# A two-attention, eight-expert token tower on one core: gather order, the last batch's buffers, and constant matrix products in four waits

## The chip, the core and the metric

The kernel is one program on one core of one Trainium2 chip. The metric is the device time of an execution in microseconds (us): the median of the timed runs. One further execution was profiled, and all views and rows of this text come from that one. Engines are named as the profile names them: PE is TensorE's matmul side and PEld its weight loads, DVE is VectorE, ACT is ScalarE, POOL is GpSimd, SP is SyncE, which here only issues DMAs.

## What is computed

The input is 4 x 512 token ids. One layer of a language model follows, in float32, with width D = 256:

```
h = table[ids] + bias                       # table is 50257 x 256
h = h + linear_attention(layernorm(h))      # 16 heads, key width 8, value width 16
h = h + ffn(layernorm(h))                   # softmax attention, then a mixture of experts

linear attention, per head:  state = state * exp(g_t) + k_t v_t^T ;  o_t = (q_t / sqrt(8)) state
                             g_t = log_sigmoid(x Wgk1 Wgk2 + b) / 16
                             out = (o * rsqrt(mean(o*o) + eps) * gnw * silu(x Wg)) Wo
ffn:  y = x + causal_softmax_attention(rmsnorm(x))          # 16 heads of 16, rotary
      y = y + sum over the top 2 of 8 experts of w * (silu(n Wgate) * (n Wup)) Wdown   # hidden 704
```

## The kernel before, in words

The program has a short opening and then four stages, each a block in which every engine has its own instruction stream. Engines wait for each other on semaphores inside a block, and all of them meet at its end.

**Opening.** SP loads the constants and the linear attention's weights, and POOL gathers the embedding rows of the first batch: a batch is 4 tiles of 128 tokens, and each tile is one indirect DMA (`gather_tokens`, line 1998).

**Linear attention** (`linear_attention`, lines 156 to 832). The four batches are software-pipelined, and in each engine's stream the order is written out by hand. Ahead of the loop over batches stand the first batch's layernorm, projections and exponentials, and the second batch's layernorm and transposes. In pass p the engines work on the scores, states and results of batch p, on the projections of batch p+1, and on the normalising and output product of batch p-1.

- POOL computes the layernorm's factors (`deviations`), gathers the other 12 tiles, adds the embedding's bias to a batch (`add_bias`, line 242), prepares `qi` (`carried_queries`) and subtracts halves of expert weights (`low_half`, line 236). It works in program order: before the change it issues all twelve gathers, then `add_bias(1)`, then `deviations(1)`.
- DVE runs `moments` (line 656), `layernorm` (line 673), `gate_bias` (line 678), `decay_sums`, `queries_and_keys` (lines 701 to 716), `queries_by_head` (line 721), `gate` (line 731), the masking of scores (`masked`, line 740), the states, `normalise` (lines 757 and 760) and `add_outputs` (line 766). Ahead of the loop its order is `decay_sums(0)`, `moments(1)`, `queries_and_keys(0)`, `queries_by_head(0)`, the two gates of batch 0, `layernorm(1)`.
- PE runs `transposes` (line 430), projections (line 435), `scores` (line 514), `outer` (line 527), `weighted` (line 542), `carried` (line 552), `mean_squares` (line 567) and `outputs` (line 578). Ahead of the loop come `transposes(1)`, then `scores(0, 0)`, `keys_up(0)`; the loop begins with the decay gate of batch 1.
- ACT copies PSUM out, takes the exponentials and splits expert weights (`high_half`, lines 347 and 351, four for each pass, each followed by a `low_half` on POOL). At a batch's end it copies the result (`results_out`, line 359), squares it (`squares`, line 366), takes the logarithm of the mean squares (line 372) and the exponential that gives one over the root (line 377).
- SP issues eight loads for the softmax attention (lines 2005 to 2010) and sixteen of raw expert weights, 352 KB each (line 2015), from the first moment of the block.

Results of all batches go through the same two buffers `oS` and `ogT`. So `results_out(b)` waits until batch b-1 is normalised, and `squares(b)` until the output product of b-1 has read `ogT`:

```
eng.wait_ge(sem["og"], b * KC)      # results_out, line 357
eng.wait_ge(sem["yp"], b * 2)       # squares, line 363
```

Scores use PSUM banks 0 to 3, results banks 4 and 5, and projections, mean squares and output products share banks 6 and 7.

**Softmax attention** (`softmax_attention`, from line 837). After the last batch's output projection (line 1242) DVE and ACT add it, form the root mean square and write `n2`. PE then transposes `n2` (line 1259) and multiplies it by the router's weights (line 1266).

**Routing** (`routing`). DVE finds the top two experts and the place of each token in a list of 39 tiles of 128 tokens. PE multiplies 32 pairs of one-hot matrices in four groups of eight (line 1687), each group after DVE has written its part. Meanwhile ACT, POOL and DVE split the down weights into halves (line 1567 is DVE's share).

**Experts** (`experts`). 39 tiles, each of one expert. POOL gathers the tokens of a tile (line 1750). PE transposes them (line 1791, `load`), runs 24 gate and up products (line 1824), transposes the hidden values (line 1835) and runs the down product of the tile before (line 1802). The first three tiles are written out, the next ones run in a loop.

## Time and profile before

| | us |
|---|---|
| median of 3 runs | 805.83 (805.03 to 806.21) |
| the profiled execution's own time | 805.98 |
| its span in the trace | 804.2 |
| opening | 0 to 12.9 |
| linear attention | 12.9 to 200.0 |
| softmax attention | 200.3 to 500.2 |
| routing | 500.5 to 539.5 |
| experts | 539.7 to the end |

| engine | busy us (share of the span) |
|---|---|
| PE | 629.3 (78%) |
| PEld | 419.1 (52%) |
| DVE | 457.0 (57%) |
| POOL | 376.7 (47%) |
| ACT | 349.5 (43%) |

PE's mean granted clock is 0.915 of the full 2.4 GHz. The shares of busy time are averages over stages with different limits, so each change has to be read in its own stage. A float32 product stands in the trace as two PE instructions; a float32 transpose as one.

### The profile page before, as it was taken

How to read it: one execution, taken by the hardware profiler on the slowest of the kernel's cores; microseconds unless marked ns; L12 is line 12 of the kernel's file. 1: busy time of each engine (PE TensorE's matmuls, PEld its weight loads, DVE VectorE, ACT ScalarE, POOL GpSimd, SP SyncE). 2: the span in 40 equal slices, each digit the busy share in tenths (PEclk: the TensorE clock that was granted, in tenths of full speed). 3: DMA queues.
4: the chain of work that ended last, by engine and by line, in shares of the span. 5: the costliest groups of instructions: out<-in, count | busy, mean ns of one | idle time of the engine just before them, and what ended most of it. 6: DMA issues, size and time to landing. Idle time of an engine off the chain costs nothing. (4 is left out here: it accounts for less than half of the span.)

```text
span 804.2 us, 15844 instructions
## 1 busy us (share of the span) xinstructions
PE 629.3 (78%) x5565; PEld 419.1 (52%) x5566; DVE 457.0 (57%) x855; ACT 349.5 (43%) x650; POOL 376.7 (47%) x420
## 2 busy tenths in 40 slices
PE   0859799986648778878878775008999999999995
PEld 0435465654324444545445434005777777777774
DVE  2377698873685576577384423873444444444442
ACT  1424557544326556546555552643333333333331
POOL 2722432230580863936639200473555555555552
PEclk9979899997868998999998987558999999999999
DMA  7900000000220020030011022630222222222222
GB/s 191 363 1 1 1 2 2 1 1 1 72 72 3 2 74 2 2 106 28 2 27 55 28 72 74 150 93 22 46 46 39 39 39 42 44 45 39 39 39 27
DMA packets 32610, 38.81 MB, mean 48 GB/s; under 512 B 8256, under 2 KB 26448, under 8 KB 32560
## 3 DMA queue, kind: packets, MB, share of 16 engines
q1 hardware_dynamic: 23056, 25.78, 10.4%
q0 software_dynamic: 9504, 12.35, 8.7%
q8 instruction: 33, 0.54, 0.3%
q14 instruction: 17, 0.14, 0.1%
HBM read 28.59 MB, written 9.45 MB: 47 GB/s over the span
## 5 line engine op out<-in xcount | busy, mean ns | idle before, releaser
L1824 PE MATMUL psum<-w_gate_up,scratch 128*128 x936 | 147.9, 315 | 1.1 <-DVE scratch L1874 1.0
L1426 DVE TENSOR_REDUCE scratch<-psum 128x2 f16<-128x768 f32 (+3 forms) x88 | 93.8, 1126 | 42.8 <-PE psum L1177 42.6
L1824 PEld LDWEIGHTS psum<-w_gate_up,scratch 128*128 128x128 f16 x936 | 91.2, 98 | 48.9 <-issue 3.0
L1039 ACT ACTIVATE scratch<-psum 128x1024 f32<-128x1024 f32 (+1 forms) x96 | 85.1, 886 | 37.4 <-PE psum L1204 36.6
L1802 PE MATMUL psum<-scratch 128*128 x663 | 78.9, 273 | 2.2 <-DVE scratch L1902 2.2
L1755 POOL DMA_INDIRECT scratch<-weights,pick x39 | 37.0, 950 | 86.9 <-DVE scratch L1884 86.3
L1893 DVE SCALAR_TENSOR_TENSOR scratch<-psum,scratch 128x352 f32<-128x352 f32 x78 | 40.9, 525 | 64.3 <-ACT scratch L1857 64.3
L1857 ACT ACTIVATE scratch<-psum 128x352 f32<-128x352 f32 x78 | 36.1, 463 | 91.1 <-PE psum L1824 91.1
L236 POOL TENSOR_TENSOR w_gate_up<-w_gate_up 128x704 f16<-128x704 f32 x16 | 26.0, 1623 | 99.0 <-ACT w_gate_up L351 99.0
L1779 POOL DMA_INDIRECT out_y<-scratch,target x39 | 63.2, 1621 | 17.9 <-issue 11.3
L1802 PEld LDWEIGHTS psum<-scratch 128*128 128x128 f16 x663 | 64.8, 98 | 9.7 <-issue 2.5
L923 POOL TENSOR_TENSOR scratch<-scratch 128x256 f32<-128x256 f32 x32 | 23.2, 724 | 96.7 <-DVE scratch L1416 96.7
L1865 ACT ACTIVATE scratch<-psum 128x640 f16<-128x640 f32 x39 | 27.4, 703 | 77.0 <-PE psum L1835 77.0
L1196 PE MATMUL psum<-scratch 64*128 64x512 f16 (+3 forms) x256 | 36.5, 325 | 30.9 <-ACT scratch L1039 27.8
L1900 DVE TENSOR_TENSOR scratch<-psum,scratch 128x640 f16<-128x640 f32 x39 | 32.2, 825 | 38.5 <-ACT scratch L1866 38.5
L1218 PE MATMUL psum<-scratch 128*32 128x256 f32 (+3 forms) x512 | 48.0, 471 | 0.0
L1750 POOL DMA_INDIRECT scratch<-tokens,source x39 | 38.5, 988 | 18.6 <-issue 11.3
L740 DVE TENSOR_TENSOR scratch<-psum,const 128x512 f32<-128x512 f32 x64 | 39.7, 682 | 10.6 <-PE psum L514 10.5
L1170 PE MATMUL psum<-scratch 64*128 64x128 f16 (+3 forms) x256 | 32.1, 309 | 15.2 <-DVE scratch L1426 15.1
L1139 PE MATMUL psum<-scratch 128*128 128x384 f16 x192 | 40.3, 356 | 4.4 <-DVE scratch L1401 2.9
L1023 ACT ACTIVATE scratch<-psum 128x512 f16<-128x512 f16 x64 | 34.9, 603 | 16.6 <-PE psum L1152 16.2
L1884 DVE TENSOR_SCALAR scratch<-psum,scratch 128x256 f32<-128x256 f32 x39 | 18.9, 484 | 33.2 <-PE psum L1802 33.2
(227 smaller groups left out, 1246.9 us busy)
## 6 DMA issues: line engine op xcount, KB each, us to landing
w_gate_up<-in_wg SPq DMA_DIRECT2D x16, 352.0 KB, 9.3
w_gate_up<-in_wu SPq DMA_DIRECT2D x16, 352.0 KB, 4.4
n<-in_wd SPq DMA_DIRECT2D x40, 128.0 KB, 2.3
tokens<-n SPq DMA_DIRECT2D x4, 512.0 KB, 3.8
out_y<-h SPq DMA_DIRECT2D x4, 512.0 KB, 4.8
n<-in_wd SPq DMA_DIRECT2D x16, 64.0 KB, 2.3
scratch<-tokens,source POOLq DMA_INDIRECT x39, 2.8
scratch<-weights,pick POOLq DMA_INDIRECT x39, 2.3
```

The costliest lines, as they stand in the source:

```text
L740: eng.tensor_tensor(att[:, g, :, :], ps[:, g, :].rearrange("p (j n) -> p j n", j=HPG), spread(c("upto"), 1, HPG), ALU.mult).then_inc(sem[" ...
L1039: eng.activation(pT[:, g // 2 % 2, 2 * i:2 * i + 2, 0:w], ps[:, slot:slot + 2, 0:w], ACT.Exp)\
L1139: m = eng.matmul(ps[:, project_bank(v, t), 0:3 * UH * HD], n1T[:, k, i, t * P:(t + 1) * P], w[:, k, j, :, v % 2, :], start=k == 0 and i == ...
L1196: eng.matmul(ps[:, bank + r, at:at + T - kt * P], kT[half_rows(r), u % 2, a, kt * P:(kt + 1) * P], qT[half_rows(r), u % 2, a, kt * P:T], s ...
L1218: m = eng.matmul(ps[32 * j:32 * j + 32, OUT, kt * P:T], va[:, u % 3, kt, h * (HD + 1):h * (HD + 1) + 32], pT[:, level % 2, j, at:at + T - ...
L1426: eng.tensor_reduce(mxn[:, :, a0:a0 + n, t], of_heads, AX.X, ALU.max, negate=True).then_inc(sem["mx"], 1)
L1750: eng.indirect_dma_start(out=xin[:, j % 2, :], out_offset=None, in_=s.tokens, in_offset=bass.IndirectOffsetOnAxis(ap=s.source[:, j:j + 1], ...
L1755: eng.indirect_dma_start(out=share[:, j % 2:j % 2 + 1], out_offset=None, in_=s.weights, in_offset=bass.IndirectOffsetOnAxis(ap=s.pick[:, j ...
L1779: eng.indirect_dma_start(out=s.out, out_offset=bass.IndirectOffsetOnAxis(ap=s.target[:, j:j + 1], axis=0), in_=y[:, j % 2, :], in_offset=N ...
L1802: m = eng.matmul(ps[:, 7, 0:D], hT[:, a, q, :], s.wd[:, bass.ds(e * len(HC) + q, 1), b, :].rearrange("p a n -> p (a n)"), start=q == 0 and ...
L1824: m = eng.matmul(ps[:, 2 * u + which, 0:HH], xT[:, r, a, k, :], w[:, bass.ds(e * KC + k, 1), b, u * HH:(u + 1) * HH] .rearrange("p a n -> ...
L1893: eng.scalar_tensor_tensor(half, ps[:, 2 * u + 1, 0:HH], 1 / W_SCALE, half, ALU.mult, ALU.mult)\
```

## The change

1. POOL gathers only the second batch's four tiles before `add_bias(1)` and `deviations(1)`; the last eight gathers come after these two and ahead of `carried_queries(0)`. SP waits for the second batch's rows before it issues anything in the linear attention's block. On DVE `layernorm(1)` goes ahead of the gates of batch 0, and on PE `scores(0, 0)` goes ahead of `transposes(1)`.
2. The last batch gets its own buffers: `last_oS` instead of `oS`, and the buffer `th` (made one tile of two halves) instead of `ogT`; its mean squares go to the scores' banks 0 and 1. `results_out` of the last batch waits for no other batch, and `squares` waits only for the last gates. PE runs `mean_squares(B-1)` ahead of `outputs(B-2)`. ACT puts the last two `high_half` calls at its end, and DVE puts `first_normalised` ahead of the last but one `add_outputs`.
3. `keep_busy` issues n products of two constants, 128 x 128 by 128 x 128 in float32, whose result nobody reads. It is called at four places: 12 ahead of the last batch's output product, 14 ahead of the last transposes of `n2`, 6, 3 and 4 after the first three groups of routing's one-hot products and 9 after the last, and 9 ahead of the first tile of the experts.

```
+def keep_busy(eng, s, bank, n):
+    for _ in range(n):
+        eng.matmul(s.psum[:, bank, 0:P], s.const("ident"), s.const("upto"), start=True, stop=True)
...
-    th = ar.take(T), ar.take(T)
+    th = ar.take(KC, T)
...
+    last_oS = more.take(KC, T)
+    oS_of = lambda b: last_oS if b + 1 == B else oS
+    ogT_of = lambda b: th if b + 1 == B else ogT
...
-    SP, MSQ, Y, Y_LAST = 6, (7, 6), (7, 6), (4, 5)
+    SP, Y, Y_LAST = 6, (7, 6), (4, 5)
+    msq_bank = lambda b, k: k if b + 1 == B else 7 - k
...
         deviations(0)
-        s.gather_tokens(eng, range(TT, NT))
+        s.gather_tokens(eng, range(TT, 2 * TT))
         add_bias(1)
         deviations(1)
+        s.gather_tokens(eng, range(2 * TT, NT))
         carried_queries(0)
...
     @block.sync
     def _(eng):
+        eng.wait_ge(s.rows_in[1], 16 * TT)
         s.load_attention_weights(eng)
...
         def results_out(b):
             eng.wait_ge(sem["oT"], b + 1)
-            if b:
+            if 0 < b < B - 1:
                 eng.wait_ge(sem["og"], b * KC)
...
         def squares(b):
-            if b:
+            if b + 1 == B:
+                eng.wait_ge(sem["sg"], B * KC)
+            elif b:
                 eng.wait_ge(sem["yp"], b * 2)
...
             high_half(4 * p + 1)
-            high_half(4 * p + 2)
+            if pre:
+                high_half(4 * p + 2)
             results_out(p)
-            high_half(4 * p + 3)
             if pre:
+                high_half(4 * p + 3)
...
         log_squares(B - 1)
         one_over_rms(B - 1)
+        high_half(X * KC - 2)
+        high_half(X * KC - 1)
...
         def mean_squares(b, k):
             eng.wait_ge(sem["sq"], b * KC + k + 1)
-            if b + 1 == B:
-                eng.wait_ge(sem["h"], (b - 1) * 2 + k + 1)
...
+        scores(0, 0)
         transposes(1, 1)
         transposes(1, 0)
-        scores(0, 0)
         keys_up(0)
...
             carried(p, 3)
+            if not pre:
+                mean_squares(p, 0)
+                mean_squares(p, 1)
             if post:
                 outputs(p - 1, 0)
                 outputs(p - 1, 1)
...
-        for k in range(KC):
-            mean_squares(B - 1, k)
+        keep_busy(eng, s, 2, 12)
         outputs(B - 1, 0)
         outputs(B - 1, 1)
...
         queries_by_head(0)
+        layernorm(1)
         gate(0, 0)
         gate(0, 1)
-        layernorm(1)
...
+            if not pre:
+                first_normalised()
             if post:
                 add_outputs(p - 1, 0)
                 add_outputs(p - 1, 1)
...
-            else:
-                first_normalised()
...
         last_output_projection(1)
+        keep_busy(eng, s, S_BANK, 14)
         n2_up(B - 1, 0, LAST_OUT)
...
             m = eng.matmul(ps[:, 2 + n // NT, 0:XT], in_row[:, n, :], in_tile[:, n, :],
                            start=n % NT == 0, stop=n % NT == NT - 1)
+            if n % 8 == 7:
+                keep_busy(eng, s, 7, (6, 3, 4, 0)[n // 8])
         m.then_inc(sem["src"], 1)
+        keep_busy(eng, s, 7, 9)
...
             if first:
+                keep_busy(eng, s, 7, 9)
                 load(0, 1)
```

## Rows read from the trace of the kernel before

**Rows 1.** Chain that ended last, two pieces: start us, length us, what
```profile
545.07 5.51 PE psum L1824 x24
...
552.57 3.75 PE psum L1824 x24
```

**Rows 2.** Timeline, start: start, length, engine, line, operation, [idle before <- releaser]
```profile
24.78 0.94 POOL L1998 DMA_INDIRECT h<-in_table,ids  x1 [0.30 <-issue]
...
36.40 2.38 POOL L242 TENSOR_TENSOR h<-h,n 128x1024 f32<-128x1024 f32 x1
...
36.81 0.61 ACT L320 ACTIVATE scratch<-scratch 128x512 f32<-128x512 f32 x1
...
38.81 1.41 DVE L656 BATCH_NORM_STATS2 scratch<-h 128x6 f32<-128x256 f32 x4 [3.70 <-POOL h L242]
...
40.60 0.69 DVE L701 SCALAR_TENSOR_TENSOR scratch<-psum,scratch 128x512 f32<-128x512 f32 x1
...
43.37 2.30 DVE L716 TENSOR_TENSOR scratch<-scratch 128x4 f32<-128x4 f32 x1
45.70 1.67 DVE L721 TENSOR_SCALAR w_gate_up<-scratch,n 128x512 f32<-128x512 f32 x4
...
49.05 2.21 PE L430 MATMUL psum<-const,scratch 128*128 128x128 f32 x8 [9.62 <-DVE scratch L673]
...
51.18 2.09 PE L514 MATMUL psum<-w_gate_up 32*128 32x256 f32 x16
...
53.81 1.88 PE L435 MATMUL psum<-scratch 128*128 128x512 f32 x4
...
55.74 0.75 DVE L678 TENSOR_SCALAR scratch<-psum,bgk 128x512 f32<-128x512 f32 x1
...
72.23 0.16 DVE L716 TENSOR_TENSOR scratch<-scratch 128x4 f32<-128x4 f32 x1
```

**Rows 3.** DMA view, 0 to 60 us: issue, count, median us to landing
```profile
h<-in_table,ids POOLq DMA_INDIRECT x16, 5.8
```

**Rows 4.** Windows, L578: us, PE busy, PEld busy, PEclk, DMA share, GB/s
```profile
149.50:153.40 3.90, 3.72 (x16) 2.96 (x16) 1.00 0.00 0
179.90:185.50 5.60, 5.41 (x16) 4.20 (x16) 0.70 0.00 0
```

**Rows 5.** Timeline, end of the linear attention
```profile
176.56 0.71 PE L552 MATMUL psum<-scratch 128*128 128x128 f32 x4
176.64 1.89 DVE L760 TENSOR_TENSOR scratch<-scratch 128x512 f32<-128x512 f32 x1
...
180.01 1.09 ACT L359 ACTIVATE scratch<-psum 128x512 f32<-128x512 f32 x2 [5.08 <-DVE scratch L760]
...
185.41 1.15 ACT L366 ACTIVATE scratch<-scratch 128x512 f32<-128x512 f32 x2 [2.82 <-PE psum L578]
...
190.45 1.15 ACT L377 ACTIVATE scratch<-scratch 128x512 f32<-128x512 f32 x2
...
199.31 0.69 DVE L766 TENSOR_TENSOR h<-h,psum 128x512 f32<-128x512 f32 x1 [1.04 <-PE psum L578]
```

**Rows 6.** Windows, router products L1266, columns as in rows 4
```profile
480.50:482.40 1.90, 1.79 (x16) 1.82 (x16) 1.00 0.67 189
496.30:499.90 3.60, 3.55 (x16) 3.48 (x16) 0.50 0.53 183
```

**Rows 7.** Timeline, end of the softmax attention, routing, first tile of the experts
```profile
486.95 1.99 PE L1242 MATMUL psum<-wo,scratch 128*128 128x256 f32 x8 [0.69 <-ACT scratch L1058]
...
493.04 2.52 PE L1259 MATMUL psum<-const,n 128*128 128x128 f32 x8 [4.09 <-DVE n L1457]
...
535.45 0.45 PE L1687 MATMUL psum<-wqkv,scratch 128*128 128x39 f16 x8 [1.29 <-DVE scratch L1630]
...
538.15 1.30 DVE L1567 SCALAR_TENSOR_TENSOR scratch<-n,scratch 128x512 f16<-128x512 f32 x2
...
543.34 0.69 PE L1791 MATMUL psum<-const,scratch 128*128 128x128 f32 x2 [7.45 <-DMA scratch<-tokens,source]
```

More of the change, by code:

```diff
@@ L153, in after, with keep_busy @@
         self.eng.wait_ge(self.sem, self.n)
+def keep_busy(eng, s, bank, n):
+    for _ in range(n):
+        eng.matmul(s.psum[:, bank, 0:P], s.const("ident"), s.const("upto"), start=True, stop=True)
 def linear_attention(nc, ctx, s):
@@ L191, in linear_attention @@
     vz = more.take(2, TT, H // 2, 4, DV)
+    last_oS = more.take(KC, T)
+    oS_of = lambda b: last_oS if b + 1 == B else oS
+    ogT_of = lambda b: th if b + 1 == B else ogT
     ps, c = s.psum, s.const
@@ L416, in _ @@
         one_over_rms(B - 1)
+        high_half(X * KC - 2)
+        high_half(X * KC - 1)
     @block.tensor
```

66 lines of the change are left out of this document (39 added, 27 removed).

## The prediction

> **What bounds the kernel now.** I read the chain that ended last first. It lies in the experts alone, where PE works without a break from its second tile on: 24 gate and up products take 5.51 us in the first tile and 3.75 in the second [rows 1]. The engines meet at each stage's end, so a stage that ends earlier moves all later ones with it. The stages therefore have to be read one by one, in the timeline around each edited place, with the granted clock from the windows beside it. What counts there is which wait ends last.
>
> **Start of the linear attention, from 24 to 56 us.** DVE stands idle for 3.70 us, until 38.81, because the second batch's `moments` wait for POOL's bias add, 36.40 to 38.78, which stands behind all twelve gathers. The work queued behind it on DVE (L701) was otherwise ready when ACT's exponentials ended at 37.42, and starts at 40.60. Then L716, four numbers wide, takes 2.30 us beside another bias add of POOL, and 0.16 where nothing stands beside it. Only then come `queries_by_head` (1.67 from 45.70), layernorm, transposes at 49.05, scores at 51.18, and the decay gate from 53.81, which releases `gate_bias` at 55.74 [rows 2].
>
> The change, worked out on the same clock:
> - The fourth of the twelve gathers is issued at 24.78 [rows 2]. With the median 5.8 us to landing [rows 3] the rows are there at 30.6, and the bias add (2.38) ends at 33.0. DVE is free at 35.11 (38.81 less 3.70). So `moments(1)` is no longer held: two microseconds are to spare. It takes 1.79 (38.81 to 40.60) and ends at 36.9.
> - L701 then waits only for ACT, 37.42. From L701 to L716 it took 2.77, so L716 starts at 40.2. POOL's bias add is elsewhere by then, but it issues gathers, a neighbour that no row here shows; between 0.16 and 2.30 I take 0.2, since there is no tensor operation beside it. `queries_by_head` ends at 42.1.
> - PE: scores (51.18 to about 53.2, 2.0) are now first and run to 44.1, during which DVE does the layernorm. Transposes take 2.2 and the copy of the last half 0.7, so batch 1's input is there at 47.0. `keys_up` takes 0.6, as between 53.2 and 53.81, and the decay gate 1.88: `gate_bias(1)` starts at 49.7 instead of 55.74, **6.0 us earlier**. With the decay gate at half clock 1.9 less, with all at full clock some 1.3 more: 4.1 to 7.3. I take 5.9.
> - What is moved behind: eight gathers, 1.25 each (the twelve fill 20.8 to 36.4), now stand on POOL between `deviations(1)`, about 38.3, and `carried_queries(0)`, which ends at 49.5. Its reader, the states' product of tile 1, comes on PE after the decay gate (49.6), so it isn't late. The third batch's bias add ends at 52, and its `moments` stand on DVE behind `gate_bias(1)` and two rounds of masking.
> - SP's 24 loads start at 30.6 at the latest instead of 12.9. That is 17.7 us later. The first user of raw weights is ACT's `high_half(0)`, behind three activations of batch 1's gate, so at about 54. Before, all loads and gathers were over by 40, 27 us after their start; even all of them from 30.6 would end at 58, and the first four of sixteen chunks are enough. I cost it at nothing.
>
> **End of the linear attention, 176 to 200 us.** `carried(3,3)` ends at 177.27. But ACT stands 5.08 us until 180.01, for batch 2 to be normalised; then squares wait 2.82 more, until 185.41, for the output products of batch 2; Exp ends at 191.60, and the last add at 200.0 [rows 5]. The eight output products (sixteen instructions) take 5.41 at a granted clock of 0.70, and 3.72 at 1.00 [rows 4].
> - Results are copied from 177.3 (1.09) and squared (1.15): 179.5. One `high_half` is gone from before them, and its POOL half no longer meets `normalise`, where L760 took 1.89; so `normalise(2)` ends 1.2 earlier, at 178.7.
> - Mean squares: two 512-column products of the form of L435, 1.88 [rows 2], from 179.0 to 180.9. `outputs(2)` follow at 3.72: 184.6. DVE adds the second half by 185.3; `first_normalised` fits ahead of that.
> - From the end of the squares to the end of Exp it took 5.04 (186.56 to 191.60): now 184.6. `normalise(3)` starts at 185.3 behind the add and took 2.9 between the Exp and the outputs; a `low_half` beside it may cost up to 1.1, I put 0.5: 188.7.
> - Twelve constant products: the router's eight take 1.79 at clock 1.00 and 3.55 at 0.50 [rows 6], that is 0.22 and 0.44 each, with 8 columns and the same weight load. The output products, 256 columns, take 3.72/8 = 0.47. Between these I take 0.24, nearest to the weight load: 2.9 us, 184.6 to 187.5, hidden behind `normalise`.
> - `outputs(3)`: 3.72 and the add 0.69: 193.2 instead of 200.0, **6.8 us**. I take 6.7. If PE's pause of 1.7 us ahead of the squares still lets the clock fall, mean squares and part of `outputs(2)` take twice as long: 4.3.
>
> **End of the softmax attention.** PE pauses from 488.94 to 493.04 [rows 7], and the router's products then run at 0.50 [rows 6]. Fourteen constant products take 3.4, to 492.3, so they are hidden; at 0.47 each they would end at 495.5 and cost 2.5. The router gains 1.76, the transposes' tail 0.35: **2.1**.
> The products ahead are of the kind that ran at full clock; behind them come eight transposes fed by DVE, then a gap, then the router. No row shows whether transposes keep the clock. The Trainium skill, page "TensorE: Matmul & The Clock Gate", section "Part 4: PE-mode transpose", says that transposes don't bring in the full clock as products do. By that rule the clock could fall ahead of the router, which is the second rival below.
>
> **Routing and the first tile.** The fourth group waits 1.29 us for DVE [rows 7]. Four constant products take 1.0 at full clock and 1.8 at half: 0 to 0.5 late. The nine behind it end at 538.1 or 539.9; DVE ends at 539.45 [rows 7]: 0 to 0.5. I take 0 for both, since by then PE has worked for seven microseconds with short gaps. The nine ahead of the first tile run from about 540.4 to 542.6, or at half clock to 544.4, while the rows arrive at 543.34. The gain at full clock is 5.51 - 3.75 = 1.76 [rows 1], plus 0.3 at the transposes: 2.1. At half clock it is that less a delay of 1.1 or more: 0.9. PE's pause before is 2.3 to 2.6 us, near the 2.7 us (177.27 to 179.97) after which the clock was found fallen, so I take **1.3**.
>
> **Sum.** 5.9 + 6.7 + 2.1 + 1.3 = 16.0. The span goes from 804.2 to 788.2, and with the 1.8 around it (805.98 less 804.2) to 790.0. The profiled execution lies 0.15 above the median of 805.83, which changes nothing here.
>
> **The rivals.**
> 1. *The constant products come too late or run at half clock.* For it: the pauses of 1.7 and 2.5 us that stay, and a clock that fell after 2.7. Start 5.9, end 4.3, router 0.4, first tile 0.8: 11.4, 794.6 us.
> 2. *The clock falls at the transposes,* as the rule above has it, worked out: 496.30 to 499.90 stays at 0.50, which gives back the router's 1.76. 791.8 us. Against it: only some 2 us of PE's work there is transposes.
> 3. *The start's gain is taken by a wait further on,* such as L716-like collisions of DVE with POOL's third bias add, now at 50 to 52, or `carried_queries(0)` behind eight gathers. 10.1 left: 795.9 us.
> 4. *Slower: the third batch's rows.* Gathers 5 to 12 are now issued beside SP's 7 MB. If their rows came later than about 60 us, `add_bias(2)` would hold all of POOL's queue and DVE's `moments(2)`, and each microsecond more would cost one. It decides from 76 us on, against a landing expected at 54; with 80 it is 810 us. Before, the same gathers ran beside the same loads and landed in 5.8.
> That the products don't hold the clock at all is rival 1 at its worst.
>
> **How the numbers follow.** Forecast 0.62, rival 1 0.16, rival 2 0.11, rival 3 0.08, rival 4 0.03. The likeliest is 790.0. Bounds: the fast end is 7.3 at the start and 2.1 at the first tile, 787.8; I put 787.5. The slow end takes in rivals 1 and 2: 795.3. Under 0.2% (1.6 us) a measurement can't tell this kernel from no change. Faster by more: all but rival 4 and a sliver, 0.96; within: 0.01; slower: 0.03.
>
> **What would show it.** Right: `gate_bias` of batch 1 near 49.7; `results_out(3)` about 0.1 us after `carried(3,3)`; both last `outputs` in 3.7 at clock 1.00; stage end 12.6 us earlier; the router in 1.8; the first tile's 24 products near 3.7. Wrong: DVE idle ahead of `gate_bias(1)` past 51, constant products that end later than what they cover, or a 24-product group of 5.5.

## The result and the profile after

| | before | after |
|---|---|---|
| median | 806.02 (805.03 to 807.34, 4 runs) | 796.21 (789.98 to 798.47, 4 runs) |
| the profiled execution's own time | 805.98 | 795.46 |
| its span | 804.2 | 793.7 |
| mean granted clock of PE | 0.915 | 0.927 |

The ratio is 0.9869, with an interval of 0.9823 to 0.9915. The change is faster, but by 9.8 us and not by 16, and the median lies 0.9 us above the range's slow end. The runs also spread more: four of them over 8.5 us. Over the whole study the changed kernel was executed 22 times: six lie at 789.3 to 792.4, sixteen at 793.7 to 801.3, the median of all is 796.0. The forecast of 790.0 lies among the six; between 792.4 and 793.7 there is no clear gap, so these are the fast end of one spread rather than a second kernel.

The first reading is a table of the stages, each taken from the first PE instruction of the next one in the timelines of both kernels:

| us | before | after | difference | forecast |
|---|---|---|---|---|
| up to the last `carried` product's end | 177.3 | 171.7 | -5.6 | -5.9 |
| from there to the softmax attention | 23.0 | 18.3 | -4.7 | -6.7 |
| softmax attention, to its last output projection | 286.6 | 289.5 | +2.9 | 0 |
| from there to the router's end | 12.9 | 10.9 | -2.0 | -2.1 |
| from there to the first gate product | 45.2 | 46.2 | +1.0 | -1.3, with the next row |
| experts from there | 259.1 | 257.1 | -2.0 | see the row above |
| span | 804.2 | 793.7 | -10.5 | -16.0 |

**Start.** The timeline, first POOL and SP, then DVE and PE, in the order of the instructions (it answers to [rows 2]):

```profile
24.78 0.95 POOL L2021 DMA_INDIRECT h<-in_table,ids  x1 [0.30 <-issue]
...
27.57 0.37 SPq L2028 DMA_DIRECT2D wqkv<-in_wq  x1
...
27.70 2.35 POOL L252 TENSOR_TENSOR h<-h,n 128x1024 f32<-128x1024 f32 x1 [1.97 <-DMA h<-in_table,ids]
...
37.58 0.69 DVE L718 SCALAR_TENSOR_TENSOR scratch<-psum,scratch 128x512 f32<-128x512 f32 x1 [0.72 <-DVE scratch L677]
...
40.30 0.15 DVE L733 TENSOR_TENSOR scratch<-scratch 128x4 f32<-128x4 f32 x1
...
42.36 1.15 PE L531 MATMUL psum<-w_gate_up 32*128 32x256 f32 x16 [2.87 <-DVE w_gate_up L738]
43.44 1.87 PE L447 MATMUL psum<-const,scratch 128*128 128x128 f32 x8
...
46.75 3.62 PE L452 MATMUL psum<-scratch 128*128 128x512 f32 x4
...
50.41 0.75 DVE L695 TENSOR_SCALAR scratch<-psum,bgk 128x512 f32<-128x512 f32 x1 [3.23 <-PE psum L452]
```

The rows of the second batch are there at 27.6 (forecast: 30.6), which releases both SP (27.57) and POOL's bias add (27.70). The products of queries and exponentials start at 37.58 (forecast: 37.4), and the four-number operation takes 0.15 instead of 2.30. `gate_bias(1)` starts at 50.41, where 49.7 was forecast and 55.74 stood before. The decay gate took 3.62 us instead of 1.88, since PE was at its lower clock; scores and transposes were faster than taken. That is 5.3 us earlier. In the other profiles of kernels with the start's edits it lies between 47.8 and 50.6, later where the clock was low in this stretch (here from 43.6 to 50.4).

**End of the linear attention.** The same view (it answers to [rows 5]):

```profile
170.99 0.71 PE L569 MATMUL psum<-scratch 128*128 128x128 f32 x4
...
171.74 1.08 ACT L371 ACTIVATE w_gate_up<-psum 128x512 f32<-128x512 f32 x2 [4.85 <-PE psum L569]
...
173.39 1.98 PE L582 MATMUL psum<-scratch,n 128*128 128x512 f32 x4 [1.69 <-ACT scratch L380]
...
175.21 3.62 PE L593 MATMUL psum<-n,scratch 128*128 128x256 f32 x16
...
178.66 2.84 PE L159 MATMUL psum<-const 128*128 128x128 f32 x24
...
179.47 0.75 DVE L775 SCALAR_TENSOR_TENSOR scratch<-w_gate_up,gnw,scratch 128x512 f32<-128x512 f32 x1
...
180.25 0.69 DVE L778 TENSOR_TENSOR scratch<-scratch 128x512 f32<-128x512 f32 x1
...
180.48 1.84 POOL L246 TENSOR_TENSOR w_gate_up<-w_gate_up 128x704 f16<-128x704 f32 x1 [9.77 <-ACT w_gate_up L363]
180.86 2.00 DVE L775 SCALAR_TENSOR_TENSOR scratch<-w_gate_up,gnw,scratch 128x512 f32<-128x512 f32 x1
...
183.65 5.34 PE L593 MATMUL psum<-n,scratch 128*128 128x256 f32 x16 [2.14 <-DVE scratch L778]
```

Both waits that the change takes away are gone: `results_out(3)` starts 0.04 us after the last carried product ends, and the squares follow at once. What the reader is to see is the two last instructions of DVE and PE. A `high_half` was moved to ACT's end, its `low_half` on POOL starts at 180.48, and DVE's operation of 0.75 us beside it takes 2.00. `normalise(3)` therefore lasts from 179.47 to 183.59, 4.1 us. The 12 constant products end at 181.50, PE pauses for 2.14 us, and the last outputs take 5.34 us. The windows of the two groups of output products, and of the router, with the columns of [rows 4] (source L593, then L1284):

```profile
175.20:178.80 3.60, 3.59 (x16) 2.85 (x15) 1.00 0.00 0
183.60:189.10 5.50, 5.34 (x16) 4.12 (x16) 0.70 0.00 0
...
488.60:490.70 2.10, 1.81 (x16) 1.72 (x16) 1.00 1.00 343
```

The clock was granted in full through batch 2's outputs and the 12 products, and still over 181.5 to 183.5, in the pause. It fell at the pause's end and was 0.50 until 186.9. Its mean over batch 3's outputs is 0.70, as batch 2's had before [rows 4]. The router's products ran at 1.00.

**Softmax attention.** Its code is unchanged, yet it takes 2.9 us more. Windows of all engines over two stretches (us, busy of PE, PEld, DVE, ACT and POOL, PEclk, DMA share, GB/s), first of the changed kernel:

```profile
449.80:460.00 10.20, 8.07 (x63) 3.25 (x64) 0.92 (x3) 4.88 (x10) 0.00 (x0) 0.50 0.01 2
473.70:477.10 3.40, 3.40 (x11) 2.68 (x10) 0.00 (x0) 0.00 (x0) 0.00 (x0) 0.50 0.11 36
```

and of the kernel before:

```profile
470.10:477.00 6.90, 5.59 (x44) 2.47 (x48) 2.14 (x6) 3.39 (x6) 0.05 (x1) 0.51 0.44 152
```

Counted from the start of the stage, the clock is low at 259.7 to 270.0 and 283.6 to 287.0 after, and at 269.8 to 276.6 before: 13.6 us of low clock in its last turn (the last pass of the stage's loop) instead of 6.8. 258.4 us into the stage the two kernels are still within 0.1 us of each other, so all of the 2.9 us stands in that last turn.

**Routing and the first tile.** The timeline of PE (it answers to [rows 7]), and one instruction each of DVE and POOL there:

```profile
481.39 3.29 PE L159 MATMUL psum<-const 128*128 128x128 f32 x28
485.65 1.95 PE L1277 MATMUL psum<-const,n 128*128 128x128 f32 x8 [0.97 <-DVE n L1476]
...
524.05 2.17 DVE L1649 TENSOR_TENSOR scratch<-quad,scratch 128x1024 f16<-128x1024 f32 x1
...
526.27 0.37 PE L1706 MATMUL psum<-wqkv,scratch 128*128 128x39 f16 x8 [2.31 <-DVE scratch L1649]
...
531.15 1.11 POOL L1772 DMA_INDIRECT scratch<-tokens,source  x1 [2.79 <-SPq L2075]
531.43 3.90 PE L159 MATMUL psum<-const 128*128 128x128 f32 x18 [2.68 <-PEq L2073]
535.16 0.38 PE L1813 MATMUL psum<-const,scratch 128*128 128x128 f32 x2
536.58 3.75 PE L1847 MATMUL psum<-w_gate_up,scratch 128*128 x24 [1.03 <-DVE scratch L1897]
```

Fourteen products take 3.29 us, 0.235 each (0.24 was taken), and end ahead of the transposes. The nine ahead of the first tile start after a pause of 2.68 us and run almost wholly at half clock (0.50 over 531.8 to 535.0). They take 3.90 and end with the clock up again: the tile's first 24 gate and up products take 3.75 us, as forecast. But they end after the rows that they were to bridge to. The tile's gather is issued at 531.15 and lands at 534.1, yet the transposes start at 535.16, 4.01 us after the issue. Before, the issue at 540.38 and the transposes at 543.34 [rows 7] lay 2.96 apart, and the transposes waited for the rows alone. So the products stood 1.0 us in the way.

The fourth group of one-hot products comes 3.66 us after the third instead of 1.74, which was not forecast. DVE's part of it took 2.17 us beside POOL's subtractions, where it took 1.21 before. This costs little: the first group came 1.6 us sooner after the router, and from the router's end to the fourth group's end it is 36.2 us instead of 36.0.

### The profile page after: what moved, and what is told of

It is laid out like the page before. It is cut to its first block and busy times, and to the rows that moved or that the text cites. A ratio compares the mean times of both kernels' runs of the same rounds, so it can differ in the third digit from the quotient of the medians.

```text
span 793.7 us, 16070 instructions
## 1 busy us (share of the span) xinstructions
PE 643.8 (81%) x5679; PEld 433.2 (55%) x5680; DVE 455.1 (57%) x855; ACT 349.2 (44%) x650; POOL 376.2 (47%) x420
## 3 DMA queue, kind: packets, MB, share of 16 engines
q1 hardware_dynamic: 23056, 25.78, 10.9%
## 5 line engine op out<-in xcount | busy, mean ns | idle before, releaser
L1847 PE MATMUL psum<-w_gate_up,scratch 128*128 x936 | 146.2, 313 | 1.1 <-DVE scratch L1897 1.0
L1041 ACT ACTIVATE scratch<-psum 128x512 f16<-128x512 f16 x64 | 34.9, 603 | 16.7 <-PE psum L1170 16.3
```

Source lines behind the costliest of these rows:

```text
L1847: m = eng.matmul(ps[:, 2 * u + which, 0:HH], xT[:, r, a, k, :], w[:, bass.ds(e * KC + k, 1), b, u * HH:(u + 1) * HH] .rearrange("p a n -> ...
```

## The experiments

Sixteen kernels ran. They stand in the order in which they were made, in four groups; kernels of one group ran on the same chip and share its runs of the kernel before. The theory after the first reading was that three sizes were off: POOL beside `normalise(3)`, the pause behind the 12 products, and the softmax attention's clock. The rival was that one of the three parts doesn't gain at all.

### The parts by themselves

**The changed kernel again**, with no edit.

> The changed kernel once more, unchanged. In the first profile of it the linear attention ended 10.3 us earlier than before, but the softmax attention, whose code is the same up to its last transposes, took 2.9 us longer (289.5 from the stage's first PE transpose to the last output projection, against 286.6), with a lower granted clock in its last 45 us. Theory S: that loss is the state of the clock at PE's pauses, which differs from execution to execution; then the timed runs spread over some 8 us (790 to 798), and this profile shows another length of that stretch, anywhere from 286 to 290. Theory T: the change itself lengthens the stage; then it is 289 to 290 again and the runs agree within 2 us.

Measured: 798.86 us (789.27 to 800.76, 6 runs), ratio 0.9914 (0.9887 to 0.9940). The profiled execution happens to be the fastest of the six, with a span of 787.5. In it batch 3's outputs start after the same pause and stay at full clock. PE's timeline:

```profile
178.06 2.84 PE L159 MATMUL psum<-const 128*128 128x128 f32 x24
183.05 3.72 PE L593 MATMUL psum<-n,scratch 128*128 128x256 f32 x16 [2.15 <-DVE scratch L778]
```

So this pause of 2.1 us isn't sure to let the clock fall, nor sure not to: one program did both. From the last carried product to the softmax attention this execution took 16.7 us against 18.3; most of its lead of 6.2 us is the softmax attention, 284.9 against 289.5.

**The start's edits alone**, the first part of the change by itself:

```
-        s.gather_tokens(eng, range(TT, NT))
+        s.gather_tokens(eng, range(TT, 2 * TT))
         add_bias(1)
         deviations(1)
+        s.gather_tokens(eng, range(2 * TT, NT))
...
+        eng.wait_ge(s.rows_in[1], 16 * TT)
         s.load_attention_weights(eng)
...
+        scores(0, 0)
         transposes(1, 1)
...
+        layernorm(1)
         gate(0, 0)
```

> The start's edits alone (four gathers first, SP's wait, scores and layernorm moved). gate_bias of batch 1 at 50.4 as in the changed kernel, 5.3 us earlier. Theory S: the median is 4 to 7 us below before (ratio 0.991 to 0.995), with some spread by the clock. Theory T, in the form that SP's later loads of expert weights disturb later stages: the linear attention ends 5.3 us earlier but the whole kernel gains under 3.

Measured: 799.61 us (796.71 to 804.05, 8 runs), ratio 0.9928 (0.9903 to 0.9954), that is 6.4 us below the 806.01 of before. `gate_bias(1)` starts at 47.96. The gain reaches the end of the kernel, so no wait further on takes it.

**The last batch's part alone**, without constant products (the buffers, the banks, the waits, the moved `high_half` calls and the moved mean squares as in the change):

```
+    oS_of = lambda b: last_oS if b + 1 == B else oS
+    ogT_of = lambda b: th if b + 1 == B else ogT
...
-            if b:
+            if 0 < b < B - 1:
                 eng.wait_ge(sem["og"], b * KC)
...
+        high_half(X * KC - 2)
+        high_half(X * KC - 1)
```

> The last batch's own buffers and the orders that go with them, no constant products. The chain from the results' copy to Exp loses its two waits as in the changed kernel. outputs(B-1) then start 1 to 2 us after PE's own pause of some 5 us, so at half clock: about 5.3 us for the eight. Both theories: the stage ends 5.0 us earlier (changed kernel: 5.0 of its 10.3), total 4 to 6 us below before. If the constant products did something at this place the stage gains less here than in the changed kernel; I expect no difference.

Measured: 808.45 us (803.70 to 809.12, 12 runs), ratio 1.0024 (1.0008 to 1.0040): slower. The two waits are gone and nothing comes of it. The timeline of DVE, POOL and PE behind the mean squares:

```profile
178.23 3.08 PE L574 MATMUL psum<-scratch,n 128*128 128x512 f32 x4 [1.69 <-ACT scratch L372]
...
186.07 2.05 POOL L240 TENSOR_TENSOR w_gate_up<-w_gate_up 128x704 f16<-128x704 f32 x1 [10.52 <-ACT w_gate_up L355]
186.78 1.89 DVE L769 TENSOR_TENSOR scratch<-scratch 128x512 f32<-128x512 f32 x1
...
191.31 6.04 PE L585 MATMUL psum<-n,scratch 128*128 128x256 f32 x16 [5.96 <-DVE scratch L769]
```

DVE's 0.69 us operation takes 1.89 twice, so `normalise(3)` takes 5.3 us (186.00 to 191.26); PE is idle for 5.96 us and the outputs run almost wholly at half clock. The end of the linear attention is 1.9 us earlier than before and the softmax attention 3.4 us longer (290.0).

The two operations beside each other behave like a lock: POOL ends at 188.12, and DVE's 0.69 from there would end at 188.81; it ended at 188.67.

The Trainium skill, page "SBUF — State Buffer", section "Who interferes with whom", says that a VectorE instruction with two inputs in SBUF and a GpSimd instruction that reads SBUF hold one shared interface in turn, the second blocking for the whole of the first. By that rule a meeting costs what is left of POOL's instruction, and the rows here agree to 0.2 us.

**The constant products alone**, at the places of the change:

```
+        keep_busy(eng, s, 2, 12)
         outputs(B - 1, 0)
...
+        keep_busy(eng, s, S_BANK, 14)
         n2_up(B - 1, 0, LAST_OUT)
...
+            if n % 8 == 7:
+                keep_busy(eng, s, 7, (6, 3, 4, 0)[n // 8])
         m.then_inc(sem["src"], 1)
+        keep_busy(eng, s, 7, 9)
...
             if first:
+                keep_busy(eng, s, 7, 9)
```

> The constant products alone, at all their places. From the first profile of the changed kernel: router 1.8 us shorter, first tile 1.7 shorter less what the products ahead of it delay (0 to 1), last output product of the linear attention 0 to 1.5 shorter. Theory S: 2 to 5 us below before. Rival: the products stand in the way as often as they help; then within 1.5 us of before.

Measured: 804.46 us (800.76 to 806.14, 12 runs), ratio 0.9979 (0.9963 to 0.9994). The router gains 1.9 us (11.0 against 12.9), but the first tile's 24 products take 5.65, so here the nine products ahead of them did not bring the clock up. The softmax attention takes 286.8, as before. The three parts give -6.4, +2.4 and -1.5: together -5.5, where the change gives 7 to 11. So two of the parts need each other.

### What joins the last batch and the products

**The changed kernel with the last two `high_half` calls ahead of `results_out(3)`**, so that no `low_half` stands beside `normalise(3)`:

```
             high_half(4 * p + 1)
-            if pre:
-                high_half(4 * p + 2)
+            high_half(4 * p + 2)
+            if not pre:
+                high_half(4 * p + 3)
             results_out(p)
...
         one_over_rms(B - 1)
-        high_half(X * KC - 2)
-        high_half(X * KC - 1)
```

> The changed kernel with the last two high_half calls ahead of results_out(B-1), so that their halves on POOL don't stand beside normalise(B-1). In the changed kernel normalise(B-1) took 4.1 us, of which one line-775 instruction 2.0 beside POOL's 1.84; in the last-batch kernel 5.3. Theory P (the collision with POOL is what the last batch's part loses): normalise(B-1) takes 2.9, PE's pause ahead of the last outputs is 0.9 instead of 2.1 us, so they more often run at full clock (3.7), and the linear attention ends 1.2 us earlier in any case; total 1 to 3 us below the changed kernel. Theory Q (only the clock's luck): no earlier end beyond the spread; results_out might even come 0.3 later, because ACT is not free at once.

Measured: 790.45 us (788.65 to 796.24, 6 runs), ratio 0.9822 (0.9790 to 0.9853). PE's timeline at the end of the linear attention:

```profile
168.89 0.71 PE L568 MATMUL psum<-scratch 128*128 128x128 f32 x4
172.74 1.98 PE L581 MATMUL psum<-scratch,n 128*128 128x512 f32 x4 [3.13 <-ACT scratch L380]
...
178.01 2.84 PE L159 MATMUL psum<-const 128*128 128x128 f32 x24
181.73 3.72 PE L592 MATMUL psum<-n,scratch 128*128 128x256 f32 x16 [0.88 <-DVE scratch L777]
```

`normalise(3)` takes 2.85 us (178.82 to 181.67), the pause behind the 12 products falls from 2.14 to 0.88, and the outputs take 3.72. In exchange the squares come 1.4 us later, and the pause ahead of the mean squares grows from 1.69 to 3.13.

The median is well below the changed kernel's, but the last batch explains only a part of it. From the last carried product to the softmax attention this execution took 16.9 us, against 18.3 in the first profile of the changed kernel. The second profile of the changed kernel, with the collision in it and the clock held, took 16.7. Of this profile's lead of 5.3 us over the first, 2.1 lie ahead of the last carried product, 1.4 at the last batch and 5.0 in the softmax attention (284.5 against 289.5), and about 3 are lost again behind it.

**The changed kernel without the products** (`keep_busy` loops zero times).

> Both other parts together, every constant product left out. If the parts add up as medians: start -6.4, last batch +2.4, so 802 (ratio 0.995). If the products are what makes the last batch's part pay (they keep the clock through the 5 us pause that this part leaves), this kernel is slower than the changed one by more than the 1.6 us that the products gained alone: 803 to 804 against 797 to 799.

Measured: 800.51 us (797.60 to 804.45, 6 runs), ratio 0.9927 (0.9898 to 0.9956). Against 796.0, the median of all executions of the changed kernel, the products are worth over 4 us beside the last batch's part, and by themselves 1.5. The four groups of the changed kernel put it between 1 us (by the ratio 0.9914) and 5. In its profile PE is idle for 5.96 us ahead of the last outputs, which take 5.78, the router takes 3.5, and the softmax attention 290.4.

**The last batch's part alone, with the halves early:** the part without products, with the last two `high_half` calls moved ahead of `results_out(3)` as above:

```
-        high_half(X * KC - 2)
-        high_half(X * KC - 1)
```

> The last batch's part alone, again without products, with the two high_half calls ahead of results_out(B-1). Theory P: normalise(B-1) 2.9 instead of 5.3 us, so the linear attention ends 2.4 us earlier than in the last-batch kernel, and the median falls from 808.5 to about 806. Theory Q: unchanged at 808.

Measured: 806.00 us (799.92 to 808.60, 12 runs), ratio 1.0002 (0.9982 to 1.0022). By the two ratios the collision cost 1.8 us, though their intervals overlap. Without it the part is still worth nothing without products, and not because it gains nothing at its own place. In the profile the outputs start after 3.55 us of idle PE and take 5.15, yet the softmax attention starts at 195.4 instead of 200.3, 4.9 us earlier. It then takes 289.8 instead of 286.6, which gives 3.2 of them back.

**The kernel before again**, one execution.

> The kernel before once more, for a second profile of it. If the stage lengths of the first were typical: linear attention 200.3, softmax attention up to the last output projection 286.6, both within 1.5 us. The clock's falls lie elsewhere in time; the total stays in 803 to 808.

Measured: 806.81 us, with a softmax attention of 286.7 where it was 286.6. A second profile of the same program repeats its stages within 0.5 us.

### The softmax attention and the bridges, one at a time

**Three products after each group of scores in the last turn of the softmax attention**, on the kernel with the halves early:

```
+                if u == U - 1 and p < NP - 1:
+                    keep_busy(eng, s, M_BANK + 2, 3)
```

> The early-halves kernel (790.5) with three more constant products after each group of scores in the softmax attention's last turn, where PE waits 1.1 to 1.5 us for ACT six times. In ten profiles the same code of this stage took 284.5 to 290.4 us, and the 290s had the clock at half through this turn. Theory S: here the stage is at 285 or less in the profile, the slow executions of 795 and more are gone, and the median is at or 1 us below the early-halves kernel. Rival: at half clock the products are 0.44 us each and stand in the way, so nothing is gained or 1 to 2 us are lost.

Measured: 797.69 us (794.06 to 799.80, 6 runs), ratio 0.9901 (0.9875 to 0.9926): 6.4 us slower than without them, by the ratios (0.9822). The windows of the last turn, of this kernel:

```profile
440.00:475.00 35.00, 30.02 (x308) 19.26 (x303) 9.79 (x19) 18.14 (x31) 1.23 (x2) 1.00 0.15 46
```

The clock stays at 1.00 throughout, against 0.83 in the changed kernel over the same stretch. Still the stage takes 292.6 us, not 284.5. Of these 8 us, 4.3 stand ahead of the first of the products, in other low stretches of the clock, and are not their doing. The eleven groups of scores with products behind them take 20.2 us at full clock, against 18.0 without products in the kernel with the halves early and 19.3 in the changed kernel, which had 10.2 us of low clock there. Three products last 0.94 us and PE's pauses there are 0.6 to 1.5 us, so some of the scores queued behind them come late. From the first of them to the last output projection it is 32.0 us, against 28.2 and 31.1. So the clock stayed up and the turn got no shorter, as the rival had it. How much of the 6.4 us is due to the products is not shown.

**The changed kernel with 21 products instead of 12 ahead of the last outputs:**

```
-        keep_busy(eng, s, 2, 12)
+        keep_busy(eng, s, 2, 21)
```

> The changed kernel with 21 instead of 12 constant products ahead of the last outputs, so that PE's pause of 2.1 us there is filled. If it is this pause that loses the clock: the eight last output products take 3.7 us and the linear attention ends 1.6 us earlier than in the profiles where they took 5.3; median 1 to 2 us below the changed kernel of this call. If POOL's collision with normalise(B-1) by itself (1.25 us, untouched here) is the larger part, less than 1.

Measured: 795.38 us (791.56 to 796.22, 6 runs), ratio 0.9867 (0.9843 to 0.9890), beside 793.58 and 0.9868 for the changed kernel on the same chip: nothing. In the profile the outputs do run in 3.72 us, but the clock fell one pause earlier, and the mean squares take almost twice their time:

```profile
173.54 3.68 PE L582 MATMUL psum<-scratch,n 128*128 128x512 f32 x4 [1.69 <-ACT scratch L380]
...
186.70 3.72 PE L593 MATMUL psum<-n,scratch 128*128 128x256 f32 x16 [1.34 <-DVE scratch L778]
```

**The kernel with the halves early, without the products in routing and ahead of the first tile:**

```
-            if n % 8 == 7:
-                keep_busy(eng, s, 7, (6, 3, 4, 0)[n // 8])
         m.then_inc(sem["src"], 1)
-        keep_busy(eng, s, 7, 9)
...
             if first:
-                keep_busy(eng, s, 7, 9)
```

> The early-halves kernel without the products in routing and ahead of the first tile. The first tile's 24 products start at half clock again, 5.2 to 5.5 us instead of 3.75, but nothing stands ahead of the tile's transposes. Predicted for these products: 1.3 us; so 791.8 against 790.5.

Measured: 798.13 us (791.94 to 801.46, 6 runs), ratio 0.9900 (0.9871 to 0.9929). The first 24 products of the experts take 6.48 us and the experts 261.5, against 257.1 to 259.1 in the profiles of changed kernels with the products. The rest of the difference to 790.45 is not shown to be theirs: in this profile the mean squares ran at half clock (3.46), as in the kernel above, and the softmax attention took 290.7, both ahead of the products that this kernel leaves out.

**The changed kernel a third time.**

> The changed kernel a third time, beside the three others on the same chip. Timed executions again from 790 to 801, median 796 to 799; the profile's linear attention 187.8 to 190.1 by whether the last outputs run at full clock, the softmax attention either near 285 or near 289.5.

Measured: 793.58 us (790.25 to 801.26, 6 runs), ratio 0.9868 (0.9824 to 0.9912). Its profiled execution repeats the first profile: outputs 5.34, softmax attention 289.5.

### Both pauses

Open was now whether the pause ahead of the mean squares or the one ahead of the outputs decides, or neither. All four kernels ran on one chip.

**The kernel with the halves early again**, with no edit.

> The kernel with the halves early once more, unchanged. Theory (its gain over the changed kernel is real and comes from the last normalisation, 2.85 us instead of 4.1, and a pause of 0.9 instead of 2.1 us ahead of the last outputs, but the pause of 3.1 us ahead of the last batch's squares in it lets the clock fall in a part of the executions): median 793 us, executions in two groups, near 789 and near 795 to 797. Rival (the first measurement stands for it): median 790.5, nearly all executions within 789 to 792. Second rival (no better than the changed kernel): 795 to 797, as the changed kernel beside it. In its profile: outputs(3) 3.7 us at full clock, normalise(3) 2.85 us, the end of the linear attention at 186.5 where the clock holds through the mean squares and near 190.7 where it doesn't.

Measured: 790.28 us (786.90 to 795.81, 6 runs), ratio 0.9808 (0.9773 to 0.9843). With the first measurement that makes 12 executions, ten of them at 786.9 to 792.2 and two at 795.8 and 796.2. The gain repeats.

**The changed kernel with both pauses bridged:**

```
             if not pre:
+                keep_busy(eng, s, 2, 6)
                 mean_squares(p, 0)
...
-        keep_busy(eng, s, 2, 12)
+        keep_busy(eng, s, 2, 21)
```

> The changed kernel with 6 products ahead of the last batch's mean squares as well (some 1.4 us of the 1.7 us pause there) and 21 instead of 12 ahead of its outputs. Theory (the pauses of PE at the end of the last batch let the clock fall, and both have to be short): mean squares 1.9 us and outputs(3) 3.7 us in the same profile, linear attention ends near 188 (normalise(3) still 4 to 5 us), timed median 793 with a narrower spread than the changed kernel's 12 us. Rival (the products themselves push the mean squares back, and the clock falls further on anyhow): median as the changed kernel, 795 to 797, and linear attention 190 or more.

Measured: 791.79 us (790.90 to 794.02, 5 runs), ratio 0.9825 (0.9803 to 0.9848), against 795.43 beside it. PE's timeline:

```profile
171.62 1.50 PE L159 MATMUL psum<-const 128*128 128x128 f32 x12
173.47 1.98 PE L582 MATMUL psum<-scratch,n 128*128 128x512 f32 x4 [0.35 <-ACT scratch L380]
175.30 3.62 PE L593 MATMUL psum<-n,scratch 128*128 128x256 f32 x16
178.75 4.85 PE L159 MATMUL psum<-const 128*128 128x128 f32 x42
183.74 3.72 PE L593 MATMUL psum<-n,scratch 128*128 128x256 f32 x16
```

POOL's collision is still there (DVE's operation takes 2.01), but no pause over 0.4 us is left there, and everything shown runs at full clock. From the last carried product to the softmax attention it takes 16.7 us. The spread over five executions is 3 us, instead of the changed kernel's 12 over 22.

**The halves early and 11 products ahead of the mean squares:**

```
             if not pre:
+                keep_busy(eng, s, 2, 11)
                 mean_squares(p, 0)
```

> The kernel with the halves early, and 11 products ahead of the last batch's mean squares (some 2.6 us of its 3.1 us pause). Theory: no pause of PE over 1 us is left between the last carried products and the end of the outputs, so mean squares take 1.9 us, outputs(3) 3.7, linear attention ends at 186 to 187 in every execution, and the timed median is 789 to 791, at or below that of the halves early without the bridge. Rival (the softmax attention's and the start's own low stretches make the spread, not this pause): median equal to the halves early again within 1 us, with two groups of executions as there.

Measured: 791.49 us (786.11 to 793.03, 6 runs), ratio 0.9809 (0.9781 to 0.9837). No execution lies above 793.1, but the median is no better than with the halves early alone: the rival's half on the median held, nearly (1.2 us apart, where it said 1). In its profile mean squares and outputs run at full clock (1.98 and 3.72). Its linear attention still ends at 189.0 and not at the 186.5 that was expected, since here the last carried product ended at 172.1, 2.5 us later than in the kernel with the halves early: the low stretches of the clock before it had fallen otherwise.

**The changed kernel a fourth time.**

> The changed kernel itself once more, so that the three kernels beside it are compared on the same chip. By its 16 executions so far: 5 in 16 near 790, the others 795 to 801, median 796. If it comes out at 790 to 792 here, its slow group belongs to the chip or the hour and not to the kernel.

Measured: 795.43 us (792.40 to 799.16, 6 runs), ratio 0.9866 (0.9838 to 0.9893). In its profile the clock fell 1 us into the mean squares, behind the pause of 1.69 us (1.00 up to 174.8, 0.50 from 174.9):

```profile
173.88 2.86 PE L582 MATMUL psum<-scratch,n 128*128 128x512 f32 x4 [1.69 <-ACT scratch L380]
176.53 4.48 PE L593 MATMUL psum<-n,scratch 128*128 128x256 f32 x16
180.85 2.84 PE L159 MATMUL psum<-const 128*128 128x128 f32 x24
187.01 3.72 PE L593 MATMUL psum<-n,scratch 128*128 128x256 f32 x16 [3.32 <-DVE scratch L778]
```

The four profiles of the changed kernel thus show all three cases: the clock fell in the mean squares once, just ahead of the last outputs twice, and at neither place once. A fall costs 1.6 to 1.7 us each time: 0.88 and 0.86 in the rows above, or 5.34 less 3.72.

## Why the prediction was wrong, step by step

**The start** was right: 5.9 taken, 5.6 found at the end of the last carried product, 6.4 in the time of the start's part alone. Two steps of its working were off without harm. The rows landed at 27.6 and not at 30.6, on a path with 2 us to spare. And the steps listed for PE add up to 49.5, where 49.7 is written. The eight gathers and SP's late loads cost nothing, and the third and fourth rivals fell with that: POOL's queue ran through, and `add_bias(2)` started at 49.84.

**The waits of the last batch** vanished as worked out. **The term made of them, 6.7, was mis-sized: it measured 4.7.** Two things went in too cheaply, and they are linked. The `low_half` beside `normalise(3)` was priced at 0.5, though 1.89 for 0.69 stood in the trace [rows 5]. `normalise(3)` took 4.1 us in three profiles of the changed kernel and 5.3 in the fourth, where POOL met two operations, against 2.85 without POOL beside it: 1.3 and 2.4. And the pause of about 1.2 us that 12 products leave behind them was given no price; with POOL's part it became 2.14, and the outputs took 5.34 instead of 3.72. The prediction's own variant at half clock, 4.3, was near what happened, but it was kept for the pause ahead of the mean squares and as a rival at 0.16. Of the four profiles of the changed kernel three show one of the two falls, so it was the likelier case.

How the 2.0 us divide is seen in the stretch from the last carried product to the softmax attention: 23.0 before, 18.3 in the profile, and 16.7 where the clock held, in the second profile of the changed kernel and with both pauses bridged. So 1.6 us of the miss are the clock's fall, and 0.4 are the rest, against a forecast of 16.3. The collision adds little by itself where the clock holds: without it the stretch takes 16.9, as the squares then come later.

That this stretch is a part of the loss is shown, then. The timed medians differ by more than it can give: 791.8 for both pauses bridged against 795.4 on the same chip, and 790.5 and 790.3 with the collision taken away. In the profiles of the latter most of the difference lies in the softmax attention, 284.5 us both times. One bridge by itself gives nothing.

**The step "the engines meet at each stage's end, so a stage that ends earlier moves all later ones with it"** failed for the softmax attention: +2.9 in the profiled execution, the largest single item of the miss. Identical code took 284.5 to 290.7 us over seventeen profiles (292.6 with the products in it). Why is only partly settled. The difference lies in low clock of its last turn: seven profiles have 6.8 us of it there and take 284.5 to 286.8, the ten others have 13.6 to 17.1 and take 288.2 to 290.7.

All four profiles of kernels without the last batch's part are among the seven (286.6 to 286.8). Of the thirteen with it, the three that reached the stage by 187.8 are among them too (284.5 to 284.9), and the ten that reached it at 188.5 or later are not. So the loss goes with the last batch's part in ten profiles of thirteen. The time of arrival by itself doesn't explain it. The last batch's part alone reached the stage at 198.4 and took 290.0; the constant products alone reached it at 198.2 and took 286.8.

Nor does the clock's course earlier in the stage. The constant products alone had their low stretches at the same places in the stage as the changed kernel, up to the last turn, their instructions at the same moments within 0.2 us, and the same pauses of PE. Windows and timeline of the constant products alone, at the stretch in which the changed kernel's clock is 0.50 (449.80:460.00 above):

```profile
457.90:468.20 10.30, 6.25 (x80) 2.94 (x80) 1.91 (x3) 8.14 (x18) 1.23 (x2) 1.00 0.01 2
459.69 0.39 PE L1203 MATMUL psum<-scratch 64*128 64x384 f16 x4 [1.12 <-ACT scratch L1046]
```

and the same instruction of the changed kernel:

```profile
451.68 0.61 PE L1214 MATMUL psum<-scratch 64*128 64x384 f16 x4 [1.12 <-ACT scratch L1057]
```

These are few profiles, and what makes the clock fall there in one kernel and not in the other stays open. The experiment that held the clock up there did not make the turn shorter.

**The router** was right, 2.0 for 2.1, and the second rival fell. The granted clock over 488.6 to 490.7 was 1.00, behind eight transposes and a gap of 0.88 us. The rule that rival was made of, from the Trainium skill, page "TensorE: Matmul & The Clock Gate", section "Part 4: PE-mode transpose", is that transposes don't bring in the full clock as products do. It isn't contradicted here, since the clock was already up; what the trace shows is that some 2 us of transposes did not lose it.

**The first tile** came out near, 1.0 for 1.3, by another sum than the forecast's. The experts gained 2.0, so the clock's full gain was there, and 1.0 was given back ahead of them. That is the constant products standing in the way, which the prediction feared and named as a sign of being wrong: at half clock the nine end at 535.3, with the rows there at 534.1. What POOL's subtractions beside DVE's `L1649` cost is at most the 0.2 by which the fourth group ends later. In the profile with both pauses bridged the nine took 2.27 us, at full clock, and the transposes waited for the rows alone, 2.98 us after the gather's issue:

```profile
531.94 0.44 PE L1814 MATMUL psum<-const,scratch 128*128 128x128 f32 x2 [0.43 <-DMA scratch<-tokens,source]
```

In three of the eleven profiles with these products the transposes came with the rows. In the eight others they came 1.0 to 1.5 us later, and in two of these the clock still wasn't up for the first 24 products (5.65 and 5.66).

**The numbers.** 0.3 at the start, 2.0 at the last batch, 2.9 in the softmax attention and 0.4 at the router and first tile make up the 5.6 us between 790.0 and the profiled execution's 795.46 (0.1 is rounding). The first rival's 794.6 was closest, and its terms for the last batch (4.3, measured 4.7) and the first tile (0.8, measured 1.0) were near for the reason that it gives. Its router (0.4, measured 2.0) was wrong and it had no softmax attention (-2.9), and these two misses partly cancel, so that its total came out so near is in part luck. The range's slow end took in rivals 1 and 2, with nothing for a changed sequence of the clock in 300 us of unchanged PE work.

**The better version** is the changed kernel with the halves early: 790.45 and 790.28, in two groups of runs, against 793.6 to 798.9 for the changed kernel. Two bridges (791.8) reach nearly as far, with a spread of 3 us over five executions; the halves early with a bridge (791.5, a spread of 7) is no better than either.

## What to carry to other kernels

A wait that is taken away shortens an end only as far as PE's clock and DVE's neighbours allow: list every pause of PE that is left on that path, treat each one after which the trace shows a fall somewhere as a coin with two sides, and put the low side into the sum when there are two of them. Constant products have to reach the instruction that they bridge to (with 12 a pause of 2.1 us was left, with 21 one of 1.3 or almost none). They have to end before what they bridge to is ready even when they run at half clock: nine of them cost 1.0 us ahead of the first tile. A stage that starts earlier isn't sure to be as long as it was, even with the same code: here 2.9 us were lost in one of 287. Before work is moved to "where it disturbs nothing", look at which two-input DVE operation stands beside POOL there.

## What was unexpected of the hardware

- The same program, on the same data, had its pauses of 1.69 and 2.14 us followed by a lower clock in some executions and by the full clock in others. The changed kernel's executions spread over 12 us (789.3 to 801.3), those of the kernel before over 6 (803.4 to 809.6 over all groups), and the five of the kernel with both pauses bridged over 3.
- Two kernels went through the same 258 us of the softmax attention within 0.2 us, with the same pauses of PE, and then one was granted 1.00 and the other 0.50 over the next 10 us.
- DVE's operations with two inputs took 1.89 us for 0.69, 2.00 for 0.75 and 2.17 for 1.21 beside POOL's tensor operations. Beside POOL's gathers, the four-number operation took 0.15 us, and 2.30 beside a bias add [rows 2].
- A constant product of 128 x 128 by 128 x 128 in float32 took 0.235 us at full clock (3.29 for 14) and 0.43 almost wholly at half clock (3.90 for 9).
